# A pair's softmax sums inverted in slots 3 and 12 instead of 1 and 9

**Trace summary.** How to read it: one execution, slowest core, us unless ns; L and a number is a source line. 1 busy time by engine, 2 the same in 40 slices (tenths; PEclk the granted TensorE clock), 3 DMA queues, 4 the chain that set the end, 5 groups by cost and what they waited for, 6 DMA issues and landing times.

```text
span 796.2 us, 12523 instructions
## 1 busy us (share of the span) xinstructions
PE 756.5 (95%) x4249; PEld 559.4 (70%) x4249; DVE 480.2 (60%) x1205; ACT 449.6 (56%) x1004; POOL 397.5 (50%) x337
## 2 busy tenths in 40 slices
PE   7869999999999999999999999999999999989795
PEld 3458676767777776767676777768676767666684
DVE  0556474756666565747575666656475656665847
ACT  2347565556566575655666565646556556564435
POOL 1244656546463636465464736363655646350334
PEclk9979999999999999999999999999999999999998
DMA  8333502021210203030202112020302010100002
GB/s 290 89 77 124 190 15 92 23 87 28 81 33 20 89 13 94 15 97 18 87 28 87 28 31 84 14 87 14 100 14 87 27 57 27 49 23 15 1 2 106
DMA packets 22592, 48.59 MB, mean 61 GB/s; under 512 B 4864, under 2 KB 5760, under 8 KB 22272
## 3 DMA queue, kind: packets, MB, share of 16 engines
q1 hardware_dynamic: 22528, 47.78, 19.2%
HBM read 35.83 MB, written 2.23 MB: 48 GB/s over the span
## 4 chain that ended last, share of the span: by engine, by line
PE 84%; DVE 11%; issue 2%; ACT 1%; DMA 1%; SPq 0%; POOL 0%; ACTq 0%; DVEq 0%
PE bank_ps L519 17%; PE bank_ps L510 14%; PE bank_ps L495 9%; PE bank_ps L499 8%; PE bank_ps L497 8%; PE bank_ps L542 4%; PE bank_ps L544 3%; PE bank_ps L543 3%; PE bank_ps L460 2%; PE bank_ps L528 2%; DVE y L1089 2%; PE bank_ps L476 2%; PE bank_ps L478 2%; PE bank_ps L479 2%; PE bank_ps L477 2%; PE bank_ps L480 2%
## 5 line engine op out<-in xcount | busy, mean ns | idle before, releaser
L1047 DVE CUSTOM_DVE_ANT_0 bank_ps<-bank_ps,maskrow 128x128 f32<-128x128 f32 (+7 forms) x256 | 195.7, 765 | 211.6 <-PE bank_ps L499 210.8
L798 ACT ACTIVATE probs_sb<-bank_ps,low_col 128x128 f32<-128x128 f32 (+7 forms) x256 | 189.9, 742 | 126.8 <-DVE low_col L1047 109.7
L787 ACT ACTIVATE turned<-bank_ps 128x512 f32<-128x512 f32 (+1 forms) x192 | 104.2, 543 | 146.1 <-PE bank_ps L510 143.9
L510 PE MATMUL bank_ps<-id,probs_sb 128*128 128x128 f32 x1152 | 169.2, 274 | 0.2 <-ACT probs_sb L798 0.2
L510 PEld LDWEIGHTS bank_ps<-id,probs_sb 128*128 128x128 f32 x1152 | 138.7, 141 | 14.3 <-ACT probs_sb L798 0.5
L946 POOL TENSOR_TENSOR q_lo<-raw,q_hi 128x512 fp32r<-128x512 f32 x62 | 79.4, 1281 | 127.7 <-ACT q_hi L761 125.5
L519 PE MATMUL bank_ps<-turned,values 128*64 128x512 f32 (+3 forms) x768 | 141.1, 496 | 0.0
L495 PE MATMUL bank_ps<-key_hi,q_hi 128*128 128x512 f32 (+5 forms) x384 | 118.4, 363 | 10.1 <-DMA key_lo<-key_lo 6.6
L495 PEld LDWEIGHTS bank_ps<-key_hi,q_hi 128*128 128x128 f32 x384 | 70.9, 190 | 61.3 <-ACT probs_sb L798 24.8
L499 PE MATMUL bank_ps<-key_hi,q_lo 128*128 128x512 f32 (+5 forms) x384 | 110.8, 343 | 0.0
L497 PE MATMUL bank_ps<-key_lo,q_hi 128*128 128x512 f32 (+5 forms) x384 | 110.8, 343 | 0.0
(11 more groups left out here) (152 smaller groups left out, 965.8 us busy)
## 6 DMA issues: line engine op xcount, KB each, us to landing
qw_sb<-in_qw SPq DMA_DIRECT2D x16, 576.0 KB, 5.8
ow_sb<-in_ow SPq DMA_DIRECT2D x16, 576.0 KB, 5.1
swp<-raw SPq DMA_DIRECT2D x128, 64.0 KB, 2.0
att<-inv_rows SPq DMA_DIRECT2D x64, 128.0 KB, 2.8
y<-in_x SPq DMA_DIRECT2D x1, 2048.0 KB, 10.2
out<-turned SPq DMA_DIRECT2D x8, 256.0 KB, 2.0
turned<-in_xT SPq DMA_DIRECT2D x4, 256.0 KB, 4.0
cos_sin<-in_tables SPq DMA_DIRECT2D x1, 1024.0 KB, 9.7
```

Of the source, the lines that this page charges most:

```text
L510: mm = pe.transpose(o[:, (j - 4 * c) * P:(j - 4 * c + 1) * P], probs(unit)[:, j * P:(j + 1) * P], id32[:, :])
L787: act.activation(turned(unit, 0), o[:, 0:n * P].rearrange("p (j q) -> p j q", j=n), ACT.Copy).then_inc(act_freed, 1)
L798: act.activation(by_piece(probs(u), u), score_ps(u), ACT.Exp, scale=-1.0, bias=low_col[:, u:u + 1], accum_out=sum_col[:, u // 8, column(u) ...
L1047: dve.tensor_tensor_reduce(out=o, in0=o, in1=by_piece(maskrow[:, S - width(u):], u), scale=-SCALE, scalar=BIG, op0=ALU.add, op1=ALU.min, a ...
```

**Timings so far.**

| | before |
|---|---|
| median of 3 runs | 800.48 us (799.51 to 801.17) |
| profiled execution, its own time | 797.98 us |
| span of the profile | 796.2 us |
| busy: PE / DVE / ACT / POOL | 756.5 / 480.2 / 449.6 / 397.5 us |
| share of the chain that ended last: PE / DVE / ACT | 84% / 11% / 1% |
| granted PE clock, mean | 0.988 of full speed |

**Task.**

```python
scores = einsum('bhsr,btr->bhst', q_lat, c_kv) + einsum('bhsd,btd->bhst', q_rope, k_rope)
scores = where(causal, scores / sqrt(128 + 64), finfo.min)
probs = softmax(scores, axis=-1)
out_lat = einsum('bhst,btr->bhsr', probs, c_kv)
out = einsum('bhsr,hdr->bhsd', out_lat, wuv)            # wuv = w_uv.reshape(32, 128, 64)
x = layernorm(x + out.transpose(0, 2, 1, 3).reshape(b, s, H * DV) @ w_out)
x = layernorm(x + ffn(x))
```

**Modification.** In DVE's program the call `invert(g - 1, 1)` stands in slot 3 of the next pair instead of slot 1, and `invert(g, 0)` stands in slot 12 of its own pair instead of slot 9. In a slot it comes after the mask of the slot's unit and after the copy of a turned block. In slot 9 it stood ahead of `add_output(2, g)`. No instruction is added or removed, and the last inverse, behind the loop, stays where it was.

```diff
             def extra(g, u):
                 nxt, old = g + 1 < PAIRS, g >= 1
-                if u == 1 and old:
+                if u == 3 and old:
                     invert(g - 1, 1)
                 if u == 8 and g == 1:
                     dve.wait_ge(ld_y, UNF)
...
                 if u == 7 and old:
                     scale_attended(g - 1, 1)
-                if u == 9:
+                if u == 12:
                     invert(g, 0)
                 if u == 8 and old:
                     add_output(0, g)
```

**After the run.** Faster: a run takes 1.6% less time than it did.

The changed kernel took 788.02 us (median of 4 runs, 786.75 to 789.33) against 800.82 us of the kernel before on the same chip (4 runs, 799.51 to 801.17): ratio 0.9843, 95% interval 0.9823 to 0.9863, so 12.8 us faster. The profiled execution took 789.33 us, with a span of 787.5 us.

The account below looks back on a forecast made before the run. The prediction took PE to bound the kernel, with 84% of the chain that ended last. Its sum was 800.48 - 15 x 0.50 = 793.0 us, with small waits 793.3 us, 8 times in 10 within 791.8 to 796.2.

Parts of the forecast that it names:

- 15 x 0.50 us: Slot 10: PE's wait for the bank that DVE's addition of slot 9 reads goes whole, 0.50 us in each of 15 pairs.
- The 0.65 us that it gave the addition to spare: Slots 9 and 10: the freed addition is done at 405.50, PE reaches the job at 406.15, 0.65 us to spare.
- moving the inverse out of slot 1 earns nothing: Slot 1: taking the inverse out gains nothing, since PE did not wait there.
- PE waits for another engine once in a pair: In a pair of 43.5 us PE waits once, in slot 10 for DVE's addition, 0.50 us.
- the inverses fit in slots 3 and 12: DVE's idle stretches of 1.39 us in slot 3 and 2.29 us in slot 12 both hold the 1.10 us.
- the way through DRAM: After the inverse, about 5.2 us: rows there at about 419 for a scale at 423.68, and 394.6 for 399.16.
- The way to a slower kernel: Slot 3: late mask or weight load makes PE wait 0.7 us in 15 pairs, 803.5 us; slower by over 0.2%: chance 0.03.
- the 0.3 us put down for small waits that come back: Whole kernel: a little may come back as small waits, so 793.3 us instead of the sum of 793.0 us.
- nothing behind takes the gain back: Slots behind slot 10: PE runs in order and waits for nothing else, so each pair becomes 0.50 us shorter.

**Why the prediction was wrong.**

I forecast 793.3 us, in a range of 791.8 to 796.2; the change gave 788.02 us against 800.82, 12.8 us instead of 7.2. The direction and the mechanism held, and the one term of the sum was too small.

**The main cause.** In slot 9 DVE made the inverse ahead of the addition that reads output job o_2 out of its PSUM bank, 1.10 us in which PE, one slot later, came to want that bank. PE (TensorE) lost 0.74 us in each of 15 pairs, 11.1 us of the 12.8. With the inverse of half 0 moved to slot 12 and nothing else, a pair fell from 43.53 to 42.79 us and the kernel took 0.9866 of the time before (0.9851 to 0.9881).

**The term that failed: 15 x 0.50 us.** I took the wait from the row of PE's matmul, `PE bank_ps L542 <- DVE y L1089: 7.5, 15, 0.5` (us in total, times, longest), and put PE's arrival at the job at 406.65 - 0.50 = 406.15 us. That is the end of the row before it, five transposes that start at 405.44 and last 0.71 us. PE does not wait for that end: in the next slot, unheld, it starts the same job 0.47 us after the same five transposes began. So it would have come at 405.91, and the loss was 0.74 us. The weight load's row in the profile of the kernel before said so: `PEld bank_ps L542 <- DVE y L1089: 11.1, 15, 0.7`. The prediction rested on the matmul rows alone. With 11.1 in place of 7.5 its sum would have been 789.4 us. The 0.65 us that it gave the addition to spare were 0.41 us for the same reason (405.91 - 405.50).

The Trainium skill, Perfetto Trace Analysis, "Tensor Engine Instruction (MATMUL, LD_WEIGHTS)", says that the profiler estimates a matmul's end from its size and does not observe it; by that rule an idle time that is counted from such an end may be off, and in the traces it is short by 0.24 us at both holds that the matmul's row shows. The Trainium skill, TensorE: Matmul & The Clock Gate, "Step-by-step: what each phase is for", says that a matmul's draining overlaps the filling of the next; the traces agree, as rows of 0.39 us (L543, L544) start 0.23 us apart. How much of the 0.24 us comes from the estimate and how much from the overlap they do not tell.

A fixed charge of 0.24 us for restarting PE, on top of the 0.50 us shown, would have given the same 0.74 us. With the reciprocal and three of the four transposes ahead of the addition, it was held up by 0.87 us and PE lost 0.51 us, and with the reciprocal and one transpose 0.36 us and nothing: hold-up less 0.36 us (1.10, 0.87 and 0.36 give 0.74, 0.51 and 0). The doses alone leave room for a larger slack with a charge behind it. What leaves none is that PE starts the held job 0.05 us behind the end of the addition (406.60 and 406.65, and with three transposes 404.65 and 404.70), so what it lost it lost ahead of that end, and a charge can be 0.05 us at most.

**That moving the inverse out of slot 1 earns nothing: right.** With that move alone the ratio was 0.9999 (0.9984 to 1.0014), and a pair took 42.80 us with both moves and 42.79 us without it.

**That PE waits for another engine once in a pair: true of the list of waits, not of PE.** In slot 8 the first output job starts 0.70 us behind its four transposes, and in slot 9, unheld, 0.36 us behind four such transposes. That 0.34 us is the same before and after the change and cost the forecast nothing.

**That the inverses fit in slots 3 and 12: right.** DVE's idle time before the mask of slot 4 went from 1.39 to 0.41 us and before that of slot 13 from 2.29 to 1.31 us, and neither stretch vanished. My check of the way through DRAM held as well: no scale waits for it. The way to a slower kernel, a mask or a load so late that PE waits, did not come about, and the 0.3 us put down for small waits that come back did not either.

**That nothing behind takes the gain back: right, and it depends on the slot.** With the inverse left in slot 9 but behind its addition the kernel took 0.9907 (0.9882 to 0.9933) and a pair 43.00 us. The next addition was then the late one, and PE lost 0.21 us in slot 11. Its profile has 1.6 us more in the last pair alone, at a lower clock.

**What the 11 us leave over.** The two comparisons of the changed kernel gave 12.8 and 14.3 us, and the one with only the inverse of half 0 moved, to slot 12, gave 11.4 us. The traces have 11.0 us of it between the first and the last scale (the multiplication of `att` by the inverses), and the same again in the second profile of the changed kernel (649.3 and 649.5 us, against 660.3).

Part of the rest is scatter ahead of the pairs. The changed kernel itself reached its first scale at 77.5 us once and at 74.5 us once. Of these 3 us, 1.5 are there at DVE's first operation (14.74 and 13.22 us), long before anything that the change touches, and over the stretch from 20 to 70 us the granted clock was 0.86 and 0.90. The clock recorded for each timed run seems to tell the same two kinds apart: in the later comparisons 14 of 20 runs of the kernel before had 0.986 or 0.987 (799.9 to 802.0 us) and 6 had 0.989 (798.6 to 799.4 us), while of the changed kernel's eight runs 3 had 0.986 (787.9 to 789.3 us) and 5 had 0.988 (786.5 to 786.8 us). So the medians compare different mixtures. Compared kind with kind the means are 12.5 and 12.3 us apart, so about 1.4 us above the 11.0 stay open. One candidate, which no trace shows, is the pair of the kernel before: its one profiled execution, 797.98 us, is shorter than every timed one, and in the kernel with only the move out of slot 1, which takes the same time, a pair took 43.60 us and not 43.53, 1.1 us more from the first to the last scale.

**What to carry to other kernels.**

Read the cost of a hold on TensorE from the distance of starts, against the same pair of jobs where nothing holds it; the matmul row's idle time leaves out the part that the overlap would have covered. The weight load's wait gave the same number here, where five short transposes stood ahead of the held job, but it is no cost by itself: in the same profile the weight loads of the scores wait 24.8 us for ACT, 0.8 us at a time, and there the row of the product with the values runs on until the matmul of the scores starts:

```profile
387.00 1.94 PE L519 MATMUL bank_ps<-turned,values 128*64 128x512 f32 x8
388.87 0.44 PE L495 MATMUL bank_ps<-key_hi,q_hi 128*128 128x384 f32 x1
```

```profile
388.87 0.19 PEld L495 LDWEIGHTS bank_ps<-key_hi,q_hi 128*128 128x128 f32 x1 [0.81 <-ACT probs_sb L798]
```

When an in-order engine has work that nobody awaits yet, put it behind everything that frees a buffer, and into a slot in which the engine sits idle before its next input: behind one release only, it may hold up the next. A hold-up costs what exceeds the slack, so look for the slack (here 0.36 us) before splitting or moving anything.

**What was new of the hardware.**

- A TensorE held for 0.51 or 0.74 us started again 0.05 us behind the end of the addition that released it, with no charge beyond that. In the one case where the release came just behind the moment at which it would have started (0.06 us) it started 0.15 us behind the addition's end; the 0.10 us more are not explained.
- A loss of 0.21 us a pair can show as no wait of the matmul at all and as 0.18 us of "issue" at the weight load. That row is time that the profile could put down to nobody, though the addition ended just ahead of it (404.49 and 404.61 us).
- The same wait can be followed by a lower clock in one run and not in another. With the inverse behind its addition, the first output job of the last pair waited 1.65 us for POOL, and over the stretch behind the wait the granted clock was 0.72 on average, part of it at the lower level (1.2 GHz); in the changed kernel's profile, with the same wait of 1.65 us, it stayed at 1.00. The last pair was 1.6 us longer by it:

```profile
696.00:702.00 6.00, 4.78 (x18) 4.20 (x19) 2.10 (x4) 1.57 (x4) 2.23 (x2) 0.72 0.01 3
```

```profile
696.00:702.00 6.00, 5.42 (x32) 4.97 (x33) 4.10 (x7) 2.83 (x7) 1.62 (x2) 1.00 0.01 3
```

So kernels whose pairs are alike to 0.1 us can differ by more than a microsecond in total through the stretches at the clock's lower level, and small changes are better read from the pair than from the whole.
